# A post-norm decoder layer on one core: attention's six middle groups written out instead of looped, and the second group's query weight split earlier on GpSimd

## The chip, the core and the metric

The kernel runs on one core of a Trainium2 chip. A core has TensorE (matmuls, with its weight loads), VectorE, ScalarE, GpSimd and the DMA queues; here nearly every DMA is issued by SyncE. Each engine runs its own list of instructions in order, and the engines wait for one another through semaphores. The metric is the device time of one launch in microseconds (us), the median over several runs.

## What is computed

Cut to what matters, the reference is one decoder layer with a norm behind each of three parts:

```python
x = layernorm(x + mamba_scan(x))            # x: 2 x 256 x 512
x = layernorm(x + cross_attention(x, ctx))  # ctx: 2 x 512 x 512
x = layernorm(x + experts_top2(x))          # 8 experts of 512 x 512, relu

def cross_attention(latents, context):
    kv = concat([context, latents])                   # 768 rows per batch
    q = rms_norm(latents @ Wq) ; k = rms_norm(kv @ Wk) ; v = kv @ Wv
    # 32 query heads, 8 key/value heads, head size 128: 8 groups of 4 heads
    probs = softmax(q @ k.T / sqrt(128))
    return (probs @ v) @ Wo
```

## The kernel before

**Stages.** The scan comes first, with the keys and values of the context on TensorE beside it; then the keys and values of the latents; then attention; then the experts. Every float32 matrix is held as a high and a low float16 part, and each product is three float16 matmul passes (hi x hi, hi x lo, lo x hi). To split a matrix is two operations: a rounding copy (the high part) and a subtraction (the low part).

**Attention.** It runs over 8 groups, one for each key/value head, and each group has 16 slots: 4 query heads times 4 tiles of 128 query rows. What each engine does in a slot is a hand-written order, `slot(g, s, ph, ...)`, of which there is one version for each of GpSimd, ScalarE, VectorE and TensorE. In slot s TensorE makes the scores of tile s (`scores`, L1294 for the context's keys, L1299 for the latents'), then at some slots a larger job of 12 matmuls, then the product of the probabilities of six slots ago with the values (`values`, L1320). The larger jobs are an output projection (`wo_job`, L1279, slots 6 to 9, not in group 0) or a query projection (`q_job`, L1256). The query projections of a group's heads 0 and 1 are made ahead, in slots 10 and 14 of the group before; those of heads 2 and 3 in slots 2 and 4 of the group itself.

VectorE takes the maximum of a tile of scores (L983), the reciprocal of the last row sum (L978), the negated bias (`negb`, L994) and the low part of the probabilities (`p_low`, L963). Behind a query projection it also makes the low part of q (`q_low`, L952), before the maximum of the next slot. ScalarE makes the exponential (L722), the high part of the probabilities (`p_high`, L702), and behind a query projection the high part of q (L691) and its square (L694). SyncE transposes the probabilities by DMA and loads weights.

**GpSimd in attention.** Its `slot` holds only two kinds of work. `cq_of` (L480) is a power of -0.5, the inverse root of a head's mean square; the one for head 3 of the group is at slot 5. It waits for VectorE's `ssq` (L957), and VectorE uses its result from slot 12 on. `w_piece` (L416 and L418) splits a quarter of a weight: a quarter of the next group's query weight at each of slots 5, 6, 7 and 8 (`A_AT`), a quarter of this group's output weight at slots 11, 12, 14 and 15 (`B_AT`). The slot numbers fix only the order on GpSimd: nothing holds a piece back to its slot but what it waits for itself. Piece 0 of the query weight waits until the four query projections that read the weight's old contents are done, the last of them in TensorE's slot 4. TensorE's `q_job` for the next group's head 0, in slot 10, waits for all four pieces. SyncE's next load of a query weight, in its slot 9, waits for them too.

**The loop.** Group 0 (`first=True`) and group 7 (`final=True`) are written out. Groups 1 to 6 are a hardware loop of two rounds with three groups in its body (L497, L736, L1014, L1371), on each of the four engines. In its body, group numbers in semaphore counts and in addresses come from registers. TensorE's body of three groups has over 3,000 weight loads and matmuls. The experts are a loop of three rounds on each engine, whose TensorE body has 96 matmuls with as many weight loads (L1428, loop at L1434). SyncE's list is written out in full in both kernels.

Of the kernel before, what the change touches and what calls it, by code (L numbers as in the profile page):

```python
# [20 lines left out]
KVH, HD, GRP = 8, 128, 4  # L21
# [3 lines left out]
SLOTS = GRP * TT  # L25
# [3 lines left out]
Q_NEXT, Q_THIS = {10: 0, 14: 1}, {2: 2, 4: 3}  # L29
SS_NEXT, SS_THIS = {12: 0, 15: 1}, {3: 2, 5: 3}  # L30
A_AT, B_AT = (5, 6, 7, 8), (11, 12, 14, 15)
A_LD, B_LD = (9, 10, 11, 12), (0, 1, 2, 3)
RING = 4
NE = 8
# [17 lines left out]
def decoder_layer(nc, xT, pieces, wx, wdt, dtb, alog, dskip, qnw, knw, wa, wb,  # L52
                  wg, bg, be, scratch, out):
    ctx = ExitStack()
    with ctx:
# [285 lines left out]
        def _(pool):  # L341
# [10 lines left out]
            def waited():  # L352


                pool.sem_inc(S["pool_waited"], 1)
# [52 lines left out]
            def w_piece(s, i, c, free=None):  # L408

                if free:  # L410
                    pool.wait_ge(*free)
                f, w, ld, h, sp_ = ((wA_f, wA, "a_ld", "a_hi", "a_split"), (wB_f, wB, "b_ld", "b_hi", "b_split"))[s]
                if c == 0:
                    pool.wait_ge(S[ld], 64 * i + 64)
                    waited()
                pool.tensor_scalar(w[0][:, c, :], f[:, c, :], 1.0, 1.0, ALU.mult, ALU.mult).then_inc(S[h], 1)  # L416
                pool.wait_ge(S[h], 4 * i + c + 1)
                last = pool.tensor_tensor(w[1][:, c, :], f[:, c, :], w[0][:, c, :], ALU.subtract)  # L418
                if c == HC - 1:
                    last.then_inc(S[sp_], 1)  # L420
# [55 lines left out]
            def cq_of(n):  # L476

                h = n[1]
                pool.wait_ge(S["ss_read"], 4 * n[0] + h + 1)
                pool.tensor_tensor(cq[:, h, :], ssq[:, h, :], half[:, 0:TT], ALU.pow).then_inc(S["cq_done"], 1)  # L480
# [4 lines left out]
            def slot(g, s, ph, first=False, final=False):  # L485
                if s in SS_THIS:
                    cq_of((g, SS_THIS[s]))
                if s in SS_NEXT and not final:
                    cq_of((g + 1, SS_NEXT[s]))
                if s in A_AT:  # L490
                    w_piece(0, g + 1, A_AT.index(s), (S["q_mm"], 4 * g + 4) if s == A_AT[0] else None)
                if s in B_AT:
                    w_piece(1, g, B_AT.index(s), (S["wo_mm"], 4 * g) if s == B_AT[0] and not first else None)

            for s in range(SLOTS):
                slot(0, s, 0, first=True)
            with pool.Fori(0, 2) as i:  # L497
                for k in range(3):
                    for s in range(SLOTS):
                        slot(3 * i + 1 + k, s, 1 + k)  # L500
            for s in range(SLOTS):
                slot(KVH - 1, s, 1, final=True)
            ln_rstd(2)
# [15 lines left out]
        def _(act):  # L519
# [126 lines left out]
            for Q in range(QUARTERS):  # L646
                j, c = divmod(Q, NCH)
# [56 lines left out]
            def o_high(n, s, free=None):  # L704
                act.wait_ge(S["pv_done"], n - LAG + 1)
                if free:
                    act.wait_ge(*free)
                act.activation(oT[0][:, (s // 4 - 2) % 4, :], PO[:, :], ACT.Copy).then_inc(S["o_hi"], 1)

            def slot(g, s, ph, first=False, final=False):  # L710
                n = SLOTS * g + s
                if s % 4 == 1 and not (first and s < 9):
                    o_high(n, s, (S["wo_mm"], 4 * g) if s == 9 and not first else None)
                act.wait_ge(S["negb_done"], n + 1)
                if s in SS_THIS:
                    act.wait_ge(S["ss_read"], 4 * g + SS_THIS[s] + 1)
                if s in SS_NEXT and not final:
                    act.wait_ge(S["ss_read"], 4 * g + 4 + SS_NEXT[s] + 1)
                if not (first and s < RING):
                    act.wait_ge(S["p_lo"], n - RING + 1)  # L720
                h, t = s // 4, s % 4
                act.activation(Pb[s % RING], ring(ph + s)[0], ACT.Exp, scale=cq[:, h, t:t + 1],  # L722
                               bias=negb[:, s:s + 1], accum_out=lsum[:, s:s + 1]).then_inc(S["exp_done"], 1)
                if not (first and s == 0):
                    p_high(g, s, first)
                if s + 1 in Q_THIS and not (first and s + 1 == 2):
                    q_evac(g, Q_THIS[s + 1])
                if s + 1 in Q_NEXT and not final:
                    q_evac(g + 1, Q_NEXT[s + 1])
# [3 lines left out]
                q_evac(0, h, q0b[h], first=True)  # L733
            for s in range(SLOTS):
                slot(0, s, 0, first=True)
            with act.Fori(0, 2) as i:  # L736
                for k in range(3):
                    for s in range(SLOTS):
                        slot(3 * i + 1 + k, s, 1 + k)
            for s in range(SLOTS):  # L740
                slot(KVH - 1, s, 1, final=True)

# [32 lines left out]
        def _(dve):  # L775
# [142 lines left out]
            for Q in range(QUARTERS):  # L918
                j, c = divmod(Q, NCH)
# [60 lines left out]
            def slot(g, s, ph, first=False, final=False):  # L980
                n = SLOTS * g + s
                dve.wait_ge(S["s_mm"], n + 1)
                dve.reduce_max(mx[:, s:s + 1], ring(ph + s)[0], AX.X).then_inc(S["mx_done"], 1)  # L983
                if not (first and s == 0):
                    recip(n, s)
                if s in SS_THIS:
                    ss_evac(g, SS_THIS[s], ring(ph + s)[3])
                if s in SS_NEXT and not final:
                    ss_evac(g + 1, SS_NEXT[s], ring(ph + s)[3])
                if s % 4 == 0:  # L990
                    dve.wait_ge(S["cq_done"], 4 * g + s // 4 + 1)
                dve.wait_ge(S["mx_done"], n + 1)

                dve.scalar_tensor_tensor(negb[:, s:s + 1], mx[:, s:s + 1], -1.0, cq[:, s // 4, s % 4:s % 4 + 1],  # L994
                                         ALU.mult, ALU.mult).then_inc(S["negb_done"], 1)
                if s % 4 == 1 and not (first and s < 9):
                    o_low(4 * g + s // 4 - 1, (s // 4 - 2) % 4)
                if not (first and s < 2):
                    p_low(n, s)
                if s + 1 in WO_AT and not first:  # L1000
                    wo_add(g - 1, WO_AT.index(s + 1))
                if s + 1 in Q_THIS and not (first and s + 1 == 2):
                    q_low(g, Q_THIS[s + 1])
                if s + 1 in Q_NEXT and not final:
                    q_low(g + 1, Q_NEXT[s + 1])
# [5 lines left out]
                    ss_evac(0, h - 1, q0b[h - 1])  # L1011
            for s in range(SLOTS):
                slot(0, s, 0, first=True)
            with dve.Fori(0, 2) as i:  # L1014
                for k in range(3):
                    for s in range(SLOTS):
                        slot(3 * i + 1 + k, s, 1 + k)
            for s in range(SLOTS):
                slot(KVH - 1, s, 1, final=True)
            END = SLOTS * KVH  # L1020
# [89 lines left out]
        def _(pe):  # L1110
# [79 lines left out]
            for Q in range(QUARTERS):  # L1190
                j, c = divmod(Q, NCH)
                r, at = divmod(Q - KV_FROM, 4)
# [132 lines left out]
            def slot(g, s, ph, first=False, final=False):  # L1325
                n = SLOTS * g + s
                if first and s == 2:
                    pe.wait_ge(S["ss_read"], 2)
                ss = None
                if s in SS_THIS:  # L1330
                    ss = (g, SS_THIS[s])
                if s in SS_NEXT and not final:
                    ss = (g + 1, SS_NEXT[s])
                scores(g, s, n, first, ph, ss)
                if s in WO_AT and not first:
                    t = WO_AT.index(s)
                    if t == 0:
                        pe.wait_ge(S["q_lo"], 4 * g + 4)
                    else:
                        pe.wait_ge(S["wo_add"], 4 * g - 4 + t)  # L1340
                    wo_job(g - 1, t)
                if s in Q_THIS and not (first and s == 2):
                    pe.wait_ge(S["q_lo"], 4 * g + Q_THIS[s])
                    q_job(g, Q_THIS[s])
                if not final:
                    if s in Q_NEXT:
                        pe.wait_ge(S["q_lo"], 4 * g + 4 + Q_NEXT[s])
                        if Q_NEXT[s] == 0 and not first:
                            pe.wait_ge(S["wo_add"], 4 * g)
                        q_job(g + 1, Q_NEXT[s])  # L1350
                if first and s == LAG:
                    pe.wait_ge(S["q_lo"], 3)
                if not (first and s < LAG):
                    values(g, s, first)
# [13 lines left out]
                pe.wait_ge(k_tx[blk], 16 * (CT + TT))  # L1368
            for s in range(SLOTS):
                slot(0, s, 0, first=True)  # L1370
            with pe.Fori(0, 2) as i:  # L1371
                for k in range(3):
                    for s in range(SLOTS):
                        slot(3 * i + 1 + k, s, 1 + k)
            for s in range(SLOTS):
                slot(KVH - 1, s, 1, final=True)

# [114 lines left out]
```

## Time and profile before

| | us |
|---|---|
| runs of the kernel before | 810.66 (median of 3; 810.35 to 811.58) |
| the profiled execution: its own time | 813.08 |
| the profiled execution: its span | 811.3 |
| TensorE busy with matmuls, share of the span | 733.5 (90%) |
| VectorE busy | 598.1 (74%) |
| ScalarE busy | 473.6 (58%) |
| GpSimd busy | 393.5 (48%) |
| groups 0 to 7 of attention begin at | 243.1, 288.1, 345.2, 402.0, 463.7, 522.5, 579.4, 636.3 |

The span runs from the first instruction recorded to the last; the profiled execution's own time is 1.8 us more than that. TensorE is busy nearly all the time, but matmuls are pipelined, so a busy share is not a share of its peak. A place where TensorE waits inside attention is therefore more telling than the shares.

### The profile page before, as it was taken

How to read it: one execution, taken by the hardware profiler on the slowest of the kernel's cores; microseconds unless marked ns; L12 is line 12 of the kernel's file. 1: busy time of each engine (PE TensorE's matmuls, PEld its weight loads, DVE VectorE, ACT ScalarE, POOL GpSimd, SP SyncE). 2: the span in 40 equal slices, each digit the busy share in tenths (PEclk: the TensorE clock that was granted, in tenths of full speed). 3: DMA queues.
4: the chain of work that ended last, by engine and by line, in shares of the span. 5: the costliest groups of instructions: out<-in, count | busy, mean ns of one | idle time of the engine just before them, and what ended most of it. 6: DMA issues, size and time to landing. Idle time of an engine off the chain costs nothing.

```text
span 811.3 us, 15392 instructions
## 1 busy us (share of the span) xinstructions
PE 733.5 (90%) x5448; PEld 451.9 (56%) x5448; DVE 598.1 (74%) x997; ACT 473.6 (58%) x1054; POOL 393.5 (48%) x347
## 2 busy tenths in 40 slices
PE   4469888889998899999999799999999998889995
PEld 2136444454455566765766575766766666554442
DVE  4988999994337876777876766876877868457665
ACT  4875687664546775675774665764855756223221
POOL 2799999945213524315324305323341354048881
PEclk8788999999999999999999999999999999999999
DMA  7802542115355797786886956886985987811311
GB/s 230 351 1 47 157 83 44 36 27 140 43 143 144 131 170 157 143 167 127 155 163 120 171 106 124 164 166 108 188 148 106 185 163 131 175 53 57 100 52 52
DMA packets 246459, 101.92 MB, mean 126 GB/s; under 512 B 230049, under 2 KB 230113, under 8 KB 245489
## 3 DMA queue, kind: packets, MB, share of 16 engines
q1 hardware_dynamic: 244432, 100.76, 58.8%
q8 instruction: 45, 0.74, 0.4%
q10 hardware_dynamic: 1952, 0.19, 0.2%
q14 instruction: 30, 0.24, 0.1%
HBM read 43.18 MB, written 1.11 MB: 55 GB/s over the span
## 4 chain that ended last, share of the span: by engine, by line
PE 50%; DVE 29%; issue 9%; ACT 6%; POOL 3%; DMA 1%; ACTq 1%; DVEq 0%; POOLq 0%
PE SR L1428 9%; PE POG L1279 9%; PE POG L1320 8%; DVE SR L870 7%; DVE mx L983 6%; PE POG L1256 5%; PE SR L1294 5%; PE SR L1130 4%; PE SR L1299 3%; PE POG L1130 3%; DVE RA L963 2%; DVE negb L994 2%; PE SR L1265 2%; ACT RB L722 1%; DVE RB L963 1%
## 5 line engine op out<-in xcount | busy, mean ns | idle before, releaser
L722 ACT ACTIVATE RB<-SR,negb,cq 128x768 f32<-128x768 f32 x128 | 126.7, 990 | 135.9 <-DVE negb L994 134.9
L480 POOL TENSOR_TENSOR cq<-ssq,half 128x4 f32<-128x4 f32 x32 | 33.2, 1038 | 236.7 <-DVE ssq L957 236.7
L418 POOL TENSOR_TENSOR RB<-RB 128x512 f16<-128x512 f32 x96 | 135.8, 1415 | 8.0
L983 DVE TENSOR_REDUCE mx<-SR 128x1 f32<-128x768 f32 x128 | 121.3, 948 | 5.7 <-PE SR L1299 5.7
L1294 PE MATMUL SR<-kTc,RA 128*128 (+1 forms) x384 | 105.2, 383 | 5.7 <-issue 4.5
L1320 PE MATMUL POG<-RA,RB 128*128 128x128 f16 x768 | 106.2, 220 | 0.0
L1320 PE MATMUL POG<-RA,Vc_hi 128*128 128x128 f16 x1024 | 93.3, 220 | 6.7 <-DVE RA L968 3.8
L416 POOL TENSOR_SCALAR RB<-RB 128x512 f16<-128x512 f32 x96 | 65.0, 677 | 55.5 <-PE POG L1279 41.4
L1320 PEld LDWEIGHTS POG<-RA,Vc_hi 128*128 (+1 forms) x1024 | 72.9, 98 | 25.0 <-issue 7.2
L1256 PE MATMUL POG<-RB 128*128 128x512 f16 x360 | 83.9, 383 | 2.6 <-POOL RB L418 2.6
L1428 PE MATMUL SR<-RB 128*128 128x512 f16 x384 | 83.5, 379 | 2.8 <-DVE RB L897 1.7
L1279 PE MATMUL POG<-RB,RA 128*128 128x512 f16 x336 | 77.1, 379 | 0.0
L399 POOL TENSOR_TENSOR RB<-RB,Vc_lo 128x1024 f32<-128x1024 f32 x32 | 74.9, 2353 | 0.6
L870 DVE TENSOR_TENSOR_SCAN SR<-SR,RB 128x1024 f32<-128x1024 f32 x32 | 73.2, 2288 | 1.3 <-POOL RB L399 0.8
L963 DVE SCALAR_TENSOR_TENSOR RA<-RB,rl,RA 128x768 f16<-128x768 f32 x64 | 68.6, 1071 | 1.0 <-ACT RA L702 0.6
L963 DVE SCALAR_TENSOR_TENSOR RB<-RB,rl 128x768 f16<-128x768 f32 x64 | 68.2, 1066 | 1.1 <-ACT RB L702 1.1
L952 DVE SCALAR_TENSOR_TENSOR RA<-POG,qkw,RA 128x512 f16<-128x512 f32 x30 | 22.5, 751 | 59.5 <-ACT RA L694 59.5
L1428 PEld LDWEIGHTS SR<-RB 128*128 128x128 f16 x384 | 37.3, 98 | 47.9 <-issue 3.5
L1299 PE MATMUL SR<-RB,RA 128*128 (+1 forms) x384 | 63.4, 274 | 0.0
L1320 PEld LDWEIGHTS POG<-RA,RB 128*128 (+1 forms) x768 | 59.5, 98 | 0.2
L702 ACT ACTIVATE RB<-RB,rl 128x768 f16<-128x768 f32 x64 | 59.1, 923 | 0.5 <-DMA RA<-RB 0.5
L702 ACT ACTIVATE RA<-RB,rl 128x768 f16<-128x768 f32 x64 | 59.2, 925 | 0.0
(145 smaller groups left out, 1295.6 us busy)
## 6 DMA issues: line engine op xcount, KB each, us to landing
RB<-wa SPq DMA_DIRECT2D x48, 256.0 KB, 4.4
RB<-wb SPq DMA_DIRECT2D x48, 256.0 KB, 4.3
RB<-scratch SPq DMA_DIRECT2D x16, 512.0 KB, 5.9
kTc<-pieces SPq DMA_DIRECT2D x4, 1024.0 KB, 9.0
RA<-be SPq DMA_DIRECT2D x1, 2048.0 KB, 7.9
RB<-xT SPq DMA_DIRECT2D x4, 256.0 KB, 3.8
Vc_hi<-pieces SPq DMA_DIRECT2D x1, 1024.0 KB, 18.0
RB<-pieces SPq DMA_DIRECT2D x1, 1024.0 KB, 19.9
```

Of the source, the lines that this page charges most:

```text
L418: last = pool.tensor_tensor(w[1][:, c, :], f[:, c, :], w[0][:, c, :], ALU.subtract)
L702: act.activation(phl[r][:, 0:KL], Pb[(s - 1) % RING], ACT.Copy, scale=rl[:, k:k + 1]).then_inc(S["p_hi"], 1)
L722: act.activation(Pb[s % RING], ring(ph + s)[0], ACT.Exp, scale=cq[:, h, t:t + 1], bias=negb[:, s:s + 1], accum_out=lsum[:, s:s + 1]).then_ ...
L870: dve.tensor_tensor_scan(scn[c % 2], scn[c % 2], W[c], 0.0, ALU.mult, ALU.add).then_inc(S["h_ready"], 1)
L963: dve.scalar_tensor_tensor(phl[r][:, KL:2 * KL], Pb[r], rl[:, k:k + 1], phl[r][:, 0:KL], ALU.mult, ALU.subtract).then_inc(S["p_lo"], 1)
L983: dve.reduce_max(mx[:, s:s + 1], ring(ph + s)[0], AX.X).then_inc(S["mx_done"], 1)
L1256: last = pe.matmul(bank[:, :], wA[w][:, c, h * HD:(h + 1) * HD], xh[a][:, c, :], start=(m == 0), stop=(m == 11))
L1279: last = pe.matmul(bank[:, :], oT[a][:, h, t * P:(t + 1) * P], wB[w][:, h, :], start=(h == 0 and (a, w) == PASS[0]), stop=(h == GRP - 1 an ...
L1294: pe.matmul(at_c, q[a][:, h, t * P:(t + 1) * P], kTc[w][:, g, b * SC:(b + 1) * SC], start=(m == 0), stop=(m == 2))
L1299: last = pe.matmul(at_x, q[a][:, h, t * P:(t + 1) * P], kTx[w][:, g, b * KX:(b + 1) * KX], start=(m == 0), stop=(m == 2))
L1320: last = pe.matmul(PO[:, t * P:(t + 1) * P], v, pt[r][:, a * KT + k, :], start=(m == 0), stop=(m == 3 * KT - 1))
L1428: last = pe.matmul(fbank[t], xh[a][:, c, t * P:(t + 1) * P], w[l][:, c, :], start=(m == 0), stop=(m == 11))
```

## The change

On GpSimd, ScalarE, VectorE and TensorE the two rounds of three groups become a Python loop that writes out groups 1 to 6, with constants in place of registers; `ph`, the position in the ring of score banks, takes the same values (1, 2, 3, 1, 2, 3). And in group 0 alone the four pieces of group 1's query weight are put at slots 3, 3, 4, 4 instead of 5, 6, 7, 8 of GpSimd's order. Within a slot `cq_of` comes before the pieces, so all four now stand between the root of head 2 (slot 3) and that of head 3 (slot 5), where they stood behind the latter.

```diff
--- before.py
+++ after.py
@@ -29,6 +29,7 @@
 Q_NEXT, Q_THIS = {10: 0, 14: 1}, {2: 2, 4: 3}
 SS_NEXT, SS_THIS = {12: 0, 15: 1}, {3: 2, 5: 3}
 A_AT, B_AT = (5, 6, 7, 8), (11, 12, 14, 15)
+A_FIRST = (3, 3, 4, 4)
 A_LD, B_LD = (9, 10, 11, 12), (0, 1, 2, 3)
 RING = 4
 NE = 8
@@ -487,17 +488,17 @@
                     cq_of((g, SS_THIS[s]))
                 if s in SS_NEXT and not final:
                     cq_of((g + 1, SS_NEXT[s]))
-                if s in A_AT:
-                    w_piece(0, g + 1, A_AT.index(s), (S["q_mm"], 4 * g + 4) if s == A_AT[0] else None)
+                for c, at in enumerate(A_FIRST if first else A_AT):
+                    if s == at:
+                        w_piece(0, g + 1, c, (S["q_mm"], 4 * g + 4) if c == 0 else None)
                 if s in B_AT:
                     w_piece(1, g, B_AT.index(s), (S["wo_mm"], 4 * g) if s == B_AT[0] and not first else None)
 
             for s in range(SLOTS):
                 slot(0, s, 0, first=True)
-            with pool.Fori(0, 2) as i:
-                for k in range(3):
-                    for s in range(SLOTS):
-                        slot(3 * i + 1 + k, s, 1 + k)
+            for g in range(1, KVH - 1):
+                for s in range(SLOTS):
+                    slot(g, s, 1 + (g - 1) % 3)
             for s in range(SLOTS):
                 slot(KVH - 1, s, 1, final=True)
             ln_rstd(2)
@@ -733,10 +734,9 @@
                 q_evac(0, h, q0b[h], first=True)
             for s in range(SLOTS):
                 slot(0, s, 0, first=True)
-            with act.Fori(0, 2) as i:
-                for k in range(3):
-                    for s in range(SLOTS):
-                        slot(3 * i + 1 + k, s, 1 + k)
+            for g in range(1, KVH - 1):
+                for s in range(SLOTS):
+                    slot(g, s, 1 + (g - 1) % 3)
             for s in range(SLOTS):
                 slot(KVH - 1, s, 1, final=True)
 
@@ -1011,10 +1011,9 @@
                     ss_evac(0, h - 1, q0b[h - 1])
             for s in range(SLOTS):
                 slot(0, s, 0, first=True)
-            with dve.Fori(0, 2) as i:
-                for k in range(3):
-                    for s in range(SLOTS):
-                        slot(3 * i + 1 + k, s, 1 + k)
+            for g in range(1, KVH - 1):
+                for s in range(SLOTS):
+                    slot(g, s, 1 + (g - 1) % 3)
             for s in range(SLOTS):
                 slot(KVH - 1, s, 1, final=True)
             END = SLOTS * KVH
@@ -1368,10 +1367,9 @@
                 pe.wait_ge(k_tx[blk], 16 * (CT + TT))
             for s in range(SLOTS):
                 slot(0, s, 0, first=True)
-            with pe.Fori(0, 2) as i:
-                for k in range(3):
-                    for s in range(SLOTS):
-                        slot(3 * i + 1 + k, s, 1 + k)
+            for g in range(1, KVH - 1):
+                for s in range(SLOTS):
+                    slot(g, s, 1 + (g - 1) % 3)
             for s in range(SLOTS):
                 slot(KVH - 1, s, 1, final=True)
```

## Rows read from the trace of the kernel before

**Rows 1.** The page: span, and part 1, busy us (share) and instructions.

```profile
span 811.3 us, 15392 instructions
PE 733.5 (90%) x5448; PEld 451.9 (56%) x5448; DVE 598.1 (74%) x997; ACT 473.6 (58%) x1054; POOL 393.5 (48%) x347
```

**Rows 2.** TensorE's loop branches by line: count, min/median/max ns, first and last start.

```profile
L1371 PEldq COMPARE_BRANCH  x2: 83/2565/5047, 458.1 to 635.5; - x2
L1434 PEldq COMPARE_BRANCH  x3: 76/222/233, 757.0 to 798.4; - x3
```

**Rows 3.** Timeline of TensorE, first matmuls of groups 2 to 6 (start, us, [idle before]).

```profile
345.15 0.81 PE L1294 MATMUL SR<-kTc,RA 128*128 x3
...
402.02 0.59 PE L1294 MATMUL SR<-kTc,RA 128*128 x2
...
463.65 1.03 PE L1294 MATMUL SR<-kTc,RA 128*128 x2 [4.47 <-issue]
...
522.48 0.59 PE L1294 MATMUL SR<-kTc,RA 128*128 x2
...
579.37 0.81 PE L1294 MATMUL SR<-kTc,RA 128*128 x3
```

**Rows 4.** Windows: PE, PEld, DVE, ACT, POOL busy, granted clock, DMA share, GB/s.

```profile
345.10:402.00 56.90, 56.35 (x516) 38.25 (x514) 42.72 (x81) 36.82 (x61) 20.93 (x20) 1.00 0.79 144
458.00:464.00 6.00, 1.53 (x21) 1.21 (x20) 3.64 (x9) 3.81 (x6) 2.77 (x3) 0.88 1.18 209
464.00:469.50 5.50, 5.50 (x33) 3.72 (x32) 2.16 (x4) 1.90 (x3) 0.00 (x0) 0.51 0.57 102
```

**Rows 5.** Timeline of TensorE, group 0: query jobs of slots 4, 10 and 14, and around.

```profile
249.91 2.75 PE L1256 MATMUL POG<-RB 128*128 128x512 f16 x12
...
265.52 0.49 PE L1299 MATMUL SR<-RB,RA 128*128 128x256 f16 x3
268.62 4.10 PE L1256 MATMUL POG<-RB 128*128 128x512 f16 x12 [2.61 <-POOL RB L418]
...
281.28 2.75 PE L1256 MATMUL POG<-RB 128*128 128x512 f16 x12
```

**Rows 6.** Timeline of GpSimd, group 0: roots of heads 2 and 3, then the pieces.

```profile
251.41 1.78 POOL L480 TENSOR_TENSOR cq<-ssq,half 128x4 f32<-128x4 f32 x1 [5.49 <-DVE ssq L957]
258.40 1.01 POOL L480 TENSOR_TENSOR cq<-ssq,half 128x4 f32<-128x4 f32 x1 [5.22 <-DVE ssq L957]
...
260.09 1.15 POOL L418 TENSOR_TENSOR RB<-RB 128x512 f16<-128x512 f32 x1
...
266.74 1.73 POOL L418 TENSOR_TENSOR RB<-RB 128x512 f16<-128x512 f32 x1
```

**Rows 7.** Timeline of VectorE, group 0: maxima of slots 4 to 9, and what is between.

```profile
255.18 0.95 DVE L983 TENSOR_REDUCE mx<-SR 128x1 f32<-128x768 f32 x1
...
257.25 0.95 DVE L983 TENSOR_REDUCE mx<-SR 128x1 f32<-128x768 f32 x1
...
260.31 0.94 DVE L994 SCALAR_TENSOR_TENSOR negb<-mx,cq 128x1 f32<-128x1 f32 x1
261.18 1.45 DVE L963 SCALAR_TENSOR_TENSOR RA<-RB,rl,RA 128x768 f16<-128x768 f32 x1
...
267.39 0.94 DVE L983 TENSOR_REDUCE mx<-SR 128x1 f32<-128x768 f32 x1
```

**Rows 8.** Timeline of ScalarE, group 0: behind slot 9's exponential, the query evacuation.

```profile
269.54 0.92 ACT L702 ACTIVATE RA<-RB,rl 128x768 f16<-128x768 f32 x1
272.76 0.69 ACT L691 ACTIVATE RA<-POG,qkw 128x512 f16<-128x512 f32 x1 [2.29 <-PE POG L1256]
```

**Rows 9.** Timeline of VectorE: the low parts of q behind TensorE's slots 10 and 14.

```profile
274.03 0.75 DVE L952 SCALAR_TENSOR_TENSOR RA<-POG,qkw,RA 128x512 f16<-128x512 f32 x1 [2.92 <-ACT RA L694]
...
285.89 0.75 DVE L952 SCALAR_TENSOR_TENSOR RA<-POG,qkw,RA 128x512 f16<-128x512 f32 x1 [1.58 <-ACT RA L694]
```

**Rows 10.** Timeline of ScalarE, group 0: evacuation behind slot 14's query job.

```profile
284.63 0.67 ACT L691 ACTIVATE RA<-POG,qkw 128x512 f16<-128x512 f32 x1
```

## The prediction

> **What bounds the kernel now.** The page's first lines come first: TensorE is busy 90% of a span of 811.3 us, no other engine over 74% [rows 1]. So the question in attention is where TensorE stands still. Read in order of time, the first matmuls of groups 2 to 6 give the length of a group: 56.87, 61.63, 58.83 and 56.89 us for groups 2 to 5 [rows 3]. Groups 2 and 5 show what a group costs when nothing is wrong; in group 2 TensorE has matmuls in flight for 56.35 us of 56.90 [rows 4]. The two long ones, 3 and 4, lie on either side of the loop's back edge. There the view of TensorE's branches has a compare-and-branch of 5047 ns at 458.1 (the other one of that line, at 635.5, leaves the loop and takes 83 ns) [rows 2], and group 4's first matmul stands behind 4.47 us of idle time that nothing released ("issue") [rows 3]. After it the granted clock is 0.51 of full speed for some 5.5 us, which is the 1.2 GHz level of 1.2 and 2.4 [rows 4]: before it fell TensorE had stood still for those 4.47 us.
>
> The other stop is in group 0. Its slot-10 query job begins at 268.62, 2.61 us late, released by GpSimd's last piece, and then needs 4.10 us where the same 12 matmuls take 2.75 elsewhere [rows 5]. GpSimd began the pieces only behind the root of head 3, which waited 5.22 us for its sum and ended at 259.4 [rows 6]. The weight's old contents were free since 252.7, when slot 4's query job ended (249.91 + 2.75) [rows 5].
>
> **The loop, part 1.** What it removes: one taken back edge on each of four engines, one set-up and one exit, and the register operations in the body. What it adds: code, which is fetched in line.
>
> Back edge on TensorE: two groups around it take 61.63 + 58.83 = 120.46 us, two plain ones 2 x 56.88 = 113.76. The difference is **6.7 us**; it holds the branch and the slow clock behind it, less what the slots behind catch up. It lies wholly on the path, since VectorE and ScalarE have no scores to read meanwhile. I take it whole, since the same work stands in both groups and only the branch is between them. The least it could be is the idle time alone, 4.5 us; the most is 5.0 for the branch and 2.7 for 5.5 us at half clock, 7.7.
>
> Back edges of VectorE, ScalarE and GpSimd: nothing, they lie beside TensorE's. If TensorE's alone were gone they might show, but all four go together.
>
> Registers: group 0 has none and the loop has them, and no row has a wait that names them. They can be worth no more than TensorE's idle time in a plain group, 56.90 - 56.35 = 0.55 us, six times: 3.3 us. The least is nothing. The near end is the likely one, since TensorE's matmuls are back to back for all but that time; I take 0.3, as a guess near that end.
>
> Instruction fetch in straight code: the loop body is itself over 3,000 TensorE instructions of straight code and its plain groups run at 56.88 us, so I add 0. The bound above is one further stall like the back edge's.
>
> One row of the Trainium skill speaks against part 1: "Advanced Engine Details and Errata", Control Flow Timing, gives some 108 ns for a compare-and-branch. By that figure the back edge would be worth 0.1 us and part 1 nearly nothing. The experts' loop fits it roughly (median 222 ns) [rows 2]; attention's back edge does not, and I go by its row.
>
> **The earlier split, part 2.** No operation, wait or DMA is added. Moved are eight GpSimd operations, in group 0 only, past one root. Piece 0 waits for slot 4's query job, over at 252.7; GpSimd comes to it at 253.2, behind the root of head 2 (251.41 + 1.78) [rows 6], so that wait holds up next to nothing. Queued behind the four pieces is now the root of head 3. They take about 8.5 us, so it ends near 263; VectorE first needs it in slot 12, which comes after 274, so 10 us of cover stand over it. SyncE's next weight load sits behind slot 9's transposition and starts no earlier; no other queue is passed.
>
> What TensorE gains looks like 2.6 + 1.35 = 4.0 us: the stall, and the slow clock behind it. But its query job would then end at about 265.9 + 2.6 = 268.5 [rows 5], and who comes next is late: ScalarE is in slot 9's `p_high` until 270.45 [rows 8]. From there L691 and L694 and then `q_low` follow; in the rows that stretch is 274.03 - 272.76 = 1.27 [rows 8, 9]. So `q_low` begins at 271.7 instead of 274.03, which is 2.3 us. From that `q_low` to the next one at 285.89 [rows 9] the pace is VectorE's and ScalarE's, not TensorE's: the query job of slot 14 ends at 283.9 [rows 5], and ScalarE takes it up at 284.63 without idle time, as soon as its own work lets it [rows 10]. So what VectorE gains is what counts, and 2.3 of the 4.0 is left.
>
> Against it stands the port. While GpSimd splits, VectorE is slower: the bias of slot 6 takes 0.94 beside a subtraction that ends as it does (260.09 + 1.15) [rows 6, 7], and `p_low` behind it 1.45. Between the maxima of slots 4 and 5 lie 2.07 us; five slots at that pace are 10.35, but the maximum of slot 9 comes 12.21 us after that of slot 4 [rows 7]: the four pieces cost VectorE 1.86. Earlier, piece 0 falls in VectorE's wait for q (free), the other three cost some 1.5 (0.8 for a bias that waits and 0.35 for each of two further slots, which is how the 1.86 divides less one slot), and GpSimd, free sooner, brings the first output-weight piece into these slots as well (0.35 to 0.86). Together 1.9 to 2.4, so slot 9 comes 0 to 0.5 later than now; I take 0.2. **Part 2: 2.3 - 0.2 = 2.1 us.** Its lower end is about -0.4 (below), its upper end 4.0.
>
> **The sum.** 6.7 + 0.3 + 2.1 = 9.1 us. The profiled execution's own time is 813.1 (span 811.3), so its like would be 804.0. The median of the runs shown, 810.66, lies 2.4 below it; taken from that, **801.6 us**.
>
> **The rivals.**
> A, *the port eats part 2.* Each of the three remaining pieces and the output piece blocks VectorE for a whole 1.15 us: 4.6 instead of 1.86, so slot 9 comes 2.7 later and part 2 loses 0.4. Time: 810.66 - 7.0 + 0.4 = 804.1. For it: the bias that waited out a subtraction. Against: four pieces cost 1.86 in all, under 0.5 each. The Trainium skill ("SBUF — State Buffer", two separate sides) has such a rule, an exclusive lock in which the loser blocks for the whole instruction; the bias agrees, the average does not.
> B, *TensorE's whole gain is kept*, if VectorE's lag is caught up before it binds: 810.66 - 7.0 - 4.0 = 799.7. Against: slot 14's evacuation without idle time.
> C, *slower.* The code behind the loop moves, and the experts' back edges, now 222 ns at the median, become misses like attention's. There are two taken ones, at 6.7 us each with the slow clock: 13.4 - 9.1 = 4.3 slower, 815.0. It decides where the body's first instructions are no longer held when the branch is taken. Against: that body has 96 matmuls, attention's over 1,500 (three groups of 516) [rows 4].
> D, *the 5.0 us are no matter of the branch* but of code that comes late anyway, and the stall stays somewhere in the straight list: 810.66 - 2.4 = 808.3. By the skill's figure for a branch this is where it should end. Against: no plain group has such a gap.
>
> **How the numbers follow.** The forecast 0.63, A 0.16, B 0.13, C 0.04, D 0.04. The forecast's own spread is 0.8 for part 1's registers, 0.5 for the back edge and 1.0 for part 2. The range takes in A and B with a little beyond: 798.8 to 804.9. A measurement of this kernel can tell about 0.2%, 1.6 us. All but C end faster by more than that: faster 0.95, same 0.01, slower 0.04.
>
> **What would show it.** In the new trace: no branch and no idle time at group 4's start, all groups 1 to 6 within 0.3 of 56.9, the granted clock 1.00 through them; in group 0, pieces from 253.2, slot 10's query job right behind its scores at full clock, `q_low` near 271.9, and groups 1 on 2.1 earlier. The prediction is wrong if TensorE shows a wait for "issue" of microseconds anywhere in groups 1 to 6, if `q_low` comes later than 273 or before 270.5, or if an expert branch takes over 1 us.

## The result, and the profile of the changed kernel

The changed kernel takes **805.04 us** (median of 6 runs, 803.71 to 805.86), the kernel before 812.02 (6 runs, among them the three shown above, 810.35 to 812.95). The ratio is 0.9919, with a 95% interval of 0.9906 to 0.9932: by it the changed kernel is 6.6 us faster (5.5 to 7.6); the medians differ by 7.0. The forecast was 801.6 with 798.8 to 804.9, a gain of 9.1. The direction and the places were right, the size was too large, and the starting point, 810.66, lay 1.4 below the median of six.

The profiled execution of the changed kernel took 804.72 us, 8.4 less than that of before (813.08). Its page begins:

```profile
span 802.9 us, 14634 instructions
...
PE 729.3 (91%) x5448; PEld 450.4 (56%) x5448; DVE 592.9 (74%) x997; ACT 473.5 (59%) x1054; POOL 394.8 (49%) x347
```

The same matmuls are there and 758 fewer instructions: 796 register operations and 12 moves and branches went, 50 separate waits came. TensorE's timeline (start, us, [idle before]) has group 0 first, then the first matmuls of groups 2 to 6:

```profile
254.13 1.05 PE L1264 MATMUL SR<-ones,RA 128*128 128x1 f32 x8 [1.15 <-ACT RA L695]
255.04 0.80 PE L1298 MATMUL SR<-RB,RA 128*128 128x256 f16 x3
...
265.90 0.40 PE L1319 MATMUL POG<-RA,Vc_hi 128*128 128x128 f16 x4 [1.79 <-DMA RA<-RB]
...
267.89 2.75 PE L1255 MATMUL POG<-RB 128*128 128x512 f16 x12
...
342.84 0.81 PE L1293 MATMUL SR<-kTc,RA 128*128 128x512 f16 x3
...
399.65 0.81 PE L1293 MATMUL SR<-kTc,RA 128*128 128x512 f16 x3
...
456.47 0.81 PE L1293 MATMUL SR<-kTc,RA 128*128 128x512 f16 x3
...
513.28 0.81 PE L1293 MATMUL SR<-kTc,RA 128*128 128x512 f16 x3
...
570.10 0.81 PE L1293 MATMUL SR<-kTc,RA 128*128 128x512 f16 x3
```

Groups 2 to 5 now last 56.81, 56.82, 56.81 and 56.82 us, where they lasted 56.87, 61.63, 58.83 and 56.89 [rows 3]. The idle 4.47 us at group 4's start are gone, and nothing stands in their place. By first matmuls, groups 1 to 6 were 348.26 us (288.08 to 636.34) and are 340.91 (286.01 to 626.92): 7.35 less. The windows (busy time of five engines, granted clock, DMA share, GB/s) show what is left of TensorE's idle time in a plain group, 56.80 - 56.31 = 0.49 against 0.55 before [rows 4], and a low clock in group 0 (0.51 of full speed, the 1.2 GHz level of 1.2 and 2.4) that the kernel before did not have there:

```profile
342.80:399.60 56.80, 56.31 (x516) 38.18 (x514) 42.68 (x81) 36.81 (x61) 20.94 (x20) 1.00 0.78 150
255.00:258.50 3.50, 3.50 (x20) 2.31 (x20) 3.46 (x5) 1.91 (x3) 3.33 (x4) 0.51 0.04 7
```

Of TensorE's branches only the experts' are left, as short as before [rows 2] (count, min/median/max ns):

```profile
L1432 PEldq COMPARE_BRANCH  x3: 76/213/235, 748.6 to 790.0; - x3
```

Group 0 answers to rows 5 to 10. GpSimd's timeline:

```profile
251.08 1.78 POOL L481 TENSOR_TENSOR cq<-ssq,half 128x4 f32<-128x4 f32 x1 [5.49 <-DVE ssq L957]
252.84 0.62 POOL L417 TENSOR_SCALAR RB<-RB 128x512 f16<-128x512 f32 x1
253.54 1.15 POOL L419 TENSOR_TENSOR RB<-RB 128x512 f16<-128x512 f32 x1
...
259.60 1.74 POOL L419 TENSOR_TENSOR RB<-RB 128x512 f16<-128x512 f32 x1
261.30 1.01 POOL L481 TENSOR_TENSOR cq<-ssq,half 128x4 f32<-128x4 f32 x1
...
263.00 1.16 POOL L419 TENSOR_TENSOR RB<-RB 128x512 f16<-128x512 f32 x1
```

VectorE's:

```profile
254.85 0.95 DVE L983 TENSOR_REDUCE mx<-SR 128x1 f32<-128x768 f32 x1
...
255.91 0.62 DVE L994 SCALAR_TENSOR_TENSOR negb<-mx,cq 128x1 f32<-128x1 f32 x1
256.46 1.45 DVE L963 SCALAR_TENSOR_TENSOR RB<-RB,rl 128x768 f16<-128x768 f32 x1
...
258.89 1.42 DVE L963 SCALAR_TENSOR_TENSOR RB<-RB,rl 128x768 f16<-128x768 f32 x1
...
263.21 0.96 DVE L994 SCALAR_TENSOR_TENSOR negb<-mx,cq 128x1 f32<-128x1 f32 x1
...
267.08 0.95 DVE L983 TENSOR_REDUCE mx<-SR 128x1 f32<-128x768 f32 x1
...
271.96 0.75 DVE L952 SCALAR_TENSOR_TENSOR RA<-POG,qkw,RA 128x512 f16<-128x512 f32 x1 [1.65 <-ACT RA L695]
...
283.82 0.75 DVE L952 SCALAR_TENSOR_TENSOR RA<-POG,qkw,RA 128x512 f16<-128x512 f32 x1 [1.58 <-ACT RA L695]
```

ScalarE's:

```profile
269.53 0.93 ACT L703 ACTIVATE RA<-RB,rl 128x768 f16<-128x768 f32 x1
270.68 0.69 ACT L692 ACTIVATE RA<-POG,qkw 128x512 f16<-128x512 f32 x1 [0.22 <-PE POG L1255]
```

The pieces follow the root of head 2 at once, and slot 10's query job waits for no piece. From the maximum of slot 4 to that of slot 9 are 12.23 us, 12.21 before [rows 7]: over these slots VectorE pays the same for GpSimd's work, only the shares fall elsewhere (a bias of 0.62 in slot 4, one of 0.96 in slot 7 beside the output weight's piece). `q_low` comes at 271.96, and attention had begun 0.33 us earlier in this execution (TensorE's first scores at 242.81 against 243.14), so the gain there is 274.03 - 0.33 - 271.96 = 1.74. The next `q_low` stands 11.86 us behind it, as before [rows 9]. Group 0 lasts 43.2 us instead of 44.9.

Where the shares fall matters for TensorE. In the kernel before, the low part of slot 3's probabilities is a VectorE operation that runs beside no piece and is done 16.3 us after attention began:

```profile
258.37 1.04 DVE L963 SCALAR_TENSOR_TENSOR RB<-RB,rl 128x768 f16<-128x768 f32 x1
```

Here it takes 1.42 us and is done at 17.5. SyncE issues its transposition 1.2 us later than before, and that then takes 5.5 us to land, not 3.8. For it TensorE waits 1.79 us in front of slot 9's `values`, where it did not wait before.

So attention gave 7.35 + 1.74 = 9.1 us in this pair of executions, the forecast's sum to a tenth. That agreement is luck: the loop gave 0.35 more than its 7.0 and the split 0.36 less than its 2.1. The pair as a whole differs by 8.4, since what lies behind attention's last scores took 0.8 longer, and the medians differ by 7.0. That gap was the question.

### The profile page after: what moved, and what is told of

It reads as the page before. It is cut to its first block, busy times and chain, and to the rows that moved or that the text cites. A ratio compares the mean times of both kernels' runs of the same rounds, so it can differ in the third digit from the quotient of the medians.

```text
span 802.9 us, 14634 instructions
## 1 busy us (share of the span) xinstructions
PE 729.3 (91%) x5448; PEld 450.4 (56%) x5448; DVE 592.9 (74%) x997; ACT 473.5 (59%) x1054; POOL 394.8 (49%) x347
## 4 chain that ended last, share of the span: by engine, by line
PE 47%; DVE 30%; ACT 8%; issue 6%; POOL 5%; DMA 3%; SPq 1%; ACTq 0%; DVEq 0%; POOLq 0%
PE SR L1426 9%; PE POG L1278 9%; DVE mx L983 6%; PE POG L1319 6%; PE POG L1255 5%; DVE SR L870 5%; DVE RA L963 4%; PE SR L1293 4%; PE POG L1129 3%; DVE negb L994 2%; DVE RB L963 2%; PE SR L1129 2%; PE SR L1298 2%; POOL RB L400 2%; PE SR L1264 2%
## 5 line engine op out<-in xcount | busy, mean ns | idle before, releaser
L1293 PE MATMUL SR<-kTc,RA 128*128 128x512 f16 x384 | 104.4, 381 | 0.9 <-ACT RB L723 0.9
L1319 PEld LDWEIGHTS POG<-RA,Vc_hi 128*128 128x128 f16 x1024 | 72.7, 98 | 26.7 <-issue 7.3
L963 DVE SCALAR_TENSOR_TENSOR RA<-RB,rl,RA 128x768 f16<-128x768 f32 x64 | 65.9, 1030 | 0.6 <-ACT RA L703 0.6
L1298 PE MATMUL SR<-RB,RA 128*128 128x256 f16 x384 | 63.4, 274 | 0.0
L1319 PEld LDWEIGHTS POG<-RA,RB 128*128 128x128 f16 x768 | 59.1, 98 | 0.0
```

The costliest lines, as they stand in the source:

```text
L963: dve.scalar_tensor_tensor(phl[r][:, KL:2 * KL], Pb[r], rl[:, k:k + 1], phl[r][:, 0:KL], ALU.mult, ALU.subtract).then_inc(S["p_lo"], 1)
L1293: pe.matmul(at_c, q[a][:, h, t * P:(t + 1) * P], kTc[w][:, g, b * SC:(b + 1) * SC], start=(m == 0), stop=(m == 2))
L1319: last = pe.matmul(PO[:, t * P:(t + 1) * P], v, pt[r][:, a * KT + k, :], start=(m == 0), stop=(m == 3 * KT - 1))
```

## The experiments

**Theories.** S: the terms are as large as this pair shows them, and the rest is spread between executions. V: the terms themselves differ between executions, because the low clock behind each of TensorE's two stops does, and the one profile of before was a high one. T: the change costs something behind attention every time (from the last slot's scores to the first expert it took 26.5 us, 25.7 before). "Low clock" is below a stretch with a granted clock of 0.50 or 0.51, the 1.2 GHz level. Runs 1 to 10 were timed beside the kernel before; 11 and 12 are single executions.

**1. The kernel before, unchanged.**

> The kernel before, unchanged. Theory S (the sizes of the prediction's terms are right as this one pair of profiled executions shows them, 7.4 us for groups 1 to 6 and 1.7 for group 0, and what is missing in the time is spread between executions): ratio 1.000 within its interval; in the new trace groups 3 and 4 are again 6.7 us longer than two plain ones. Theory V (the back edge's price differs between executions, because the stretch at half clock behind it does): ratio 1.000 too, but groups 3 and 4 are longer by another sum, between 4 and 6.7 us, with a shorter or no low-clock stretch behind the branch.

811.63 us (12 runs, 809.90 to 816.17), ratio 1.0009 (0.9990 to 1.0029). Its profiled execution took 809.91, and its stops are smaller. Its branch, timeline and windows:

```profile
L1371 PEldq COMPARE_BRANCH  x2: 83/2268/4452, 456.3 to 631.9; - x2
```

```profile
268.04 2.75 PE L1256 MATMUL POG<-RB 128*128 128x512 f16 x12 [2.61 <-POOL RB L418]
...
400.16 0.81 PE L1294 MATMUL SR<-kTc,RA 128*128 x3
...
461.20 1.46 PE L1294 MATMUL SR<-kTc,RA 128*128 x3 [3.88 <-issue]
...
518.90 0.81 PE L1294 MATMUL SR<-kTc,RA 128*128 x3
```

```profile
456.00:461.10 5.10, 1.32 (x21) 1.12 (x19) 3.79 (x9) 3.81 (x6) 2.24 (x3) 1.00 1.03 192
461.10:464.50 3.40, 3.30 (x20) 2.37 (x21) 1.12 (x3) 0.00 (x0) 0.54 (x1) 0.50 0.90 178
```

The branch is 4.45 us instead of 5.05, the half clock behind it lasts 3.4 us, and groups 3 and 4 together 518.90 - 400.16 = 118.74 instead of 120.46. Slot 10's query job has its wait of 2.61 but takes 2.75 instead of 4.10: no low clock. This is what theory V said. Of the 3.2 us between the same kernel's two profiled executions (813.08 and 809.91), 1.72 lie at the back edge and 1.3 in group 0 (43.6 instead of 44.9); the rest, 0.6 before attention and 0.3 the other way behind it, nearly cancels.

**2. The changed kernel, unchanged.**

> The changed kernel, unchanged. Theory S: ratio 0.989 to 0.992, groups 1 to 6 again 56.8 us each, and the stretch between attention's last slot and the first expert near 25.7 us as before, since the 0.8 us it was longer is a late transposition that comes and goes. Theory T (the change costs something behind attention, every time): the stretch is 26.5 us again, and the transpositions behind the last slot are late again.

803.68 us (6 runs, 802.20 to 806.44), ratio 0.9901 (0.9875 to 0.9928): 8.0 us faster than the runs of the kernel before made beside it (811.83, 23 runs). Groups 1 to 6 last 56.82 or 56.83 each. From the last slot to the first expert it took 24.7 us. Theory T falls. The wait for slot 3's transposition is there again, with 1.68 us.

**3. The loop written out, the split at its old slots** (`A_FIRST = A_AT`).

```diff
-A_FIRST = (3, 3, 4, 4)
+A_FIRST = A_AT
```

> The loop written out, the query weight split at its old slots. Theory S: 6.7 to 7.4 us faster than before, about 804.7 against 812.0 (ratio 0.9915); group 0 lasts 45.0 us with the wait for GpSimd's last piece. Theory V: less, 5 to 6 us on the mean (ratio 0.993 to 0.994). Were most of the gain the split's, it would be near 0.998.

804.11 us (6 runs), ratio 0.9905 (0.9880 to 0.9930): 7.7 us faster (5.7 to 9.7). Group 0 lasted 43.7 us, not 45.0: no low clock behind the wait for GpSimd in this execution. The interval holds S's 6.7 to 7.4 and just reaches V's 5 to 6: this run alone does not decide between them. Nor can its time be told from the changed kernel's 805.04 and 803.68, so what the split adds rests on run 4 and on the profiles of group 0.

**4. The earlier split alone, the loop kept.**

```diff
+A_FIRST = (3, 3, 4, 4)
...
-                if s in A_AT:
-                    w_piece(0, g + 1, A_AT.index(s), (S["q_mm"], 4 * g + 4) if s == A_AT[0] else None)
+                for c, at in enumerate(A_FIRST if first else A_AT):
+                    if s == at:
+                        w_piece(0, g + 1, c, (S["q_mm"], 4 * g + 4) if c == 0 else None)
```

> The earlier split alone, the loop kept. Theory S: 1.7 to 2.1 us faster (ratio 0.9975 to 0.998), group 0 43.3 us. Theory V says the same of this run. If the dip of the clock that the changed kernel's trace has at 255 to 258 us comes of the earlier split, it stands here again and the gain stays under 2; if the port eats the gain, ratio 1.000.

810.11 us (12 runs, 809.51 to 811.95), ratio 0.9979 (0.9962 to 0.9996): 1.7 us (0.3 to 3.1). Group 0 lasted 43.1 us, with half clock again from 255.8 to 259.2, and with 1.61 us of wait for slot 3's transposition, whose operation on VectorE took 1.42 us again. The back edge: branch 4.60, groups 3 and 4 together 118.6 us.

**5. Only TensorE's loop written out.** The other three engines keep `Fori`, and the split is the old one.

```diff
-            with pe.Fori(0, 2) as i:
-                for k in range(3):
-                    for s in range(SLOTS):
-                        slot(3 * i + 1 + k, s, 1 + k)
+            for g in range(1, KVH - 1):
+                for s in range(SLOTS):
+                    slot(g, s, 1 + (g - 1) % 3)
```

> Only TensorE's loop is written out; GpSimd, ScalarE and VectorE keep theirs, and the split is the old one. Theory H (each engine's back edge misses by itself, and the others' lie hidden beside TensorE's): VectorE and ScalarE now stall 3 to 5 us at their own back edge near 461 us, TensorE waits for them, and the kernel gains only 1 to 3 us over before. Theory P (only TensorE's body is too long to be held, the others' are not): it is as fast as with all four written out and the old split, ratio 0.9905.

810.52 us (12 runs), ratio 0.9989 (0.9972 to 1.0005): 0.9 us (at most 2.3), of the 7.7 that all four together give. VectorE's timeline and its branches show why:

```profile
460.84 1.04 DVE L963 SCALAR_TENSOR_TENSOR RA<-RB,rl,RA 128x768 f16<-128x768 f32 x1
465.61 0.96 DVE L983 TENSOR_REDUCE mx<-SR 128x1 f32<-128x768 f32 x1 [3.73 <-issue]
```

```profile
L1014 DVEq COMPARE_BRANCH  x2: 55/59/63, 460.9 to 634.7; - x2
L1014 DVEq FUSED_REGOPS  x2: 92/92/92, 290.3 to 465.5; - x2
```

The scores for that maximum were complete by 460.4. VectorE's branch is shown as 63 ns, and its next operation comes 3.73 us late, released by nothing. The register operation that begins the body shows where the time goes: it stands at 465.5, 4.54 us after the branch. ScalarE and GpSimd do not stall so:

```profile
L736 ACTq COMPARE_BRANCH  x2: 40/47/54, 461.2 to 634.9; - x2
L736 ACTq FUSED_REGOPS  x2: 68/71/74, 290.4 to 461.5; - x2
```

ScalarE's body begins 0.29 us after its branch, GpSimd's 0.17. So theory H holds for VectorE and fails for ScalarE, which it had stalling too. In the kernel before VectorE's stall is just as long (branch at 460.7, body at 465.3), but it ends before the first scores behind TensorE's own stall are complete, for which VectorE's next maximum waits until 465.8. The other engines' back edges cost nothing only so long as TensorE's stands over VectorE's. By this profile groups 3 and 4 together last 116.85 us, still 3.2 more than in the changed kernel, with no low clock behind the stall. In this execution group 0 took 46.2 us: slot 10's query job needed 5.28 us for its 12 matmuls, a third length.

**6. The other three written out, TensorE's loop kept.** The same edit for `pool`, `act` and `dve`, against the kernel before.

> The loops of GpSimd, ScalarE and VectorE written out, TensorE's kept, the old split. Both theories: TensorE's branch is still 4.4 to 5.1 us, groups 3 and 4 together 4.8 to 6.7 us over two plain ones, ratio 0.999 to 1.000. If the wide spread of the kernel before (809 to 816 us) comes from the other engines' back edges, this one's runs stay within 3 us of each other; if from TensorE's, they spread as before.

811.42 us (12 runs, 809.36 to 816.33), ratio 1.0004 (0.9984 to 1.0024). Branch 4.74 us, groups 3 and 4 together 119.0. The runs spread as the kernel's before, which speaks against these three engines' back edges as the source of the spread. VectorE's stall is gone here and nothing is gained, so before it was wholly covered.

**7. One piece ahead of the root, three behind it**, the loop written out.

```diff
-A_FIRST = (3, 3, 4, 4)
+A_FIRST = (3, 5, 5, 5)
```

> The changed kernel with one piece of the query weight ahead of the root and three behind it (slots 3, 5, 5, 5). Theory D (the early pieces slow VectorE by the port in slots 4 to 6, TensorE then stands still there and its clock falls to half, which gives back 1.4 us of the gain): no low clock at 255 us, slots 5 and 6 take 3.3 and 2.0 us, group 0 lasts 42.9 to 43.2 us; time within 0.5 us of the changed kernel. Rival (the gain of four ahead is that the pieces end early): slot 10 waits for GpSimd until some 266.2, group 0 at 43.3 or more.

803.60 us (5 runs), ratio 0.9895 (0.9873 to 0.9918). Group 0 lasted 42.6 us, better than expected, with no low clock near 255. TensorE's timeline has slot 10's job 0.18 us late, which costs nothing:

```profile
266.11 2.75 PE L1255 MATMUL POG<-RB 128*128 128x512 f16 x12 [0.18 <-POOL RB L419]
```

In time it cannot be told from the changed kernel. Slot 3's operation on VectorE took 1.04 us here, its transposition landed in 3.6, and the 1.8 us wait in slot 9 is gone. So of this and theory D's low clock, both of which went, either may have given the 0.5 us of group 0.

**8. The same, and group 0's first output-weight piece held back** until slot 10's query job is done.

```diff
-w_piece(1, g, B_AT.index(s), (S["wo_mm"], 4 * g) if s == B_AT[0] and not first else None)
+w_piece(1, g, B_AT.index(s), None if s != B_AT[0] else (S["q_mm"], 5) if first else (S["wo_mm"], 4 * g))
```

> As the last one, and group 0's first piece of the output weight waits for slot 10's query job, so that it falls in VectorE's wait for q. By the port's price (0.9 us of a bias in slot 7) group 0 is 0.5 to 0.9 us shorter than in the last run, 42.2 to 42.6 us, no low clock there, and the time 0.5 to 1 us below the changed kernel's. If the query job of slot 10 binds instead, group 0 is as long as in the last run.

804.95 us (6 runs), ratio 0.9913 (0.9892 to 0.9933). Neither the 0.5 to 1 us below the changed kernel came, nor a shorter group 0: it lasted 42.6 us again. VectorE's stretch from slot 4 to slot 9 was 0.37 shorter (11.86), but the low clock near 255 was back, from 254.9 to 258.3, though only one piece had gone ahead, in VectorE's wait for q. So it does not hang on pieces that slow VectorE, as theory D of run 7 had it, and group 0 is no longer with it than run 7's without it. That leaves the late transposition as the likelier source of the 0.5 us; the held piece differs too, so this is not shown. This execution spent 28.3 us between the last slot's scores and the first expert, 4 us more than run 7's; TensorE's timeline there waits for the transposed probabilities:

```profile
688.06 0.40 PE L1319 MATMUL POG<-RA,Vc_hi 128*128 128x128 f16 x4 [2.21 <-DMA RA<-RA]
```

**9 and 10. Group 7's loads of an expert weight behind the last transposition**, once on run 7's kernel, once on the kernel before.

```diff
-                if s in A_LD:
+                if s in A_LD and g < KVH - 1:
...
             w_whole(1, KVH)
+            w_whole(0, KVH + 1)
             w_whole(1, KVH + 1)
```

> One piece ahead of the root, and group 7's four loads of an expert weight are issued behind the last transposition instead of between the transpositions of slots 9 to 12. Theory E (the time behind attention's last slot, 24.3 to 28.3 us in ten profiles, differs because these loads and the last transpositions share the DMA engines): the stretch is 24 to 24.5 us, and the time 1 to 2 us below one piece ahead alone (803.6), with runs within 2.5 us of each other. Rival: the transpositions are late by themselves, stretch and spread stay.

> The kernel before, with only those four loads moved behind the last transposition. Theory E: 1 to 2 us faster than before (ratio 0.998), the stretch 24 to 24.5 us, and runs no longer spread from 809 to 816. Theory B (the spread of the kernel before is the back edge's own, whose code arrives now sooner, now later): the slowest runs are still over 4 us above the fastest.

On run 7's kernel: 803.68 us (6 runs, 800.93 to 804.75), ratio 0.9894 (0.9868 to 0.9920), the same as without; the stretch was 24.3 us in both. Theory E had expected 1 to 2 us less, and runs within 2.5 us of each other: both missed. On the kernel before: 810.37 (12 runs, 807.95 to 812.31, beside 809.95 to 815.37 of the kernel before, run beside it), ratio 0.9981 (0.9964 to 0.9997), stretch 23.8. Here the gain of 1.5 us (0.2 to 2.9) is as theory E had it, so it has one run for it and one that missed, though there the stretch was short to begin with. Theory B's mark, slowest over 4 us above fastest, was reached by a hair (4.36). Its execution had the longer low clock at the back edge (120.2 us for groups 3 and 4) and the middle length in group 0 (44.9).

**11 and 12. Two more profiles of the kernel before.**

> A further profile of the unchanged kernel before, for the back edge's price. Groups 3 and 4 together over two plain ones: theory V, 4.8 to 5.3 us with 3.4 us of low clock behind the branch, as in three of the four looks; 6.7 us with 6.8 us of low clock would make the first profile the usual case.

> One more profile of the unchanged kernel before, for how often each size occurs. Seven profiles with a back edge on TensorE or with the late split show two levels: groups 3 and 4 together 4.8 to 5.4 us over two plain ones with 3.4 us of low clock, or 6.4 to 6.7 with 6.8 us; group 0 at 43.7 us, or at 45.0 with a low clock behind its stall. This one should fall on one of the levels for each, and its time follow them: 809.9 to 811 us with both low, 812 to 813 with both high.

The first took 810.90 us: groups 3 and 4 118.8, group 0 43.7, the shorter length of both. The second took 814.78 us: 119.0, but group 0 46.2, the third length, and 1.6 us more in the experts, behind a low clock at 721.5. The window over its slot-10 query job:

```profile
267.40:274.30 6.90, 5.87 (x20) 2.60 (x21) 3.41 (x5) 3.43 (x6) 2.62 (x3) 0.51 0.70 132
```

The expectation knew only two lengths for group 0 and missed: one stop alone, at its third length, and the experts made the slowest profile of all.

**The profiles together** (us, by first weight loads, which in group 0 of the first two give 45.0 and 43.7 where the matmuls give 44.9 and 43.6; for groups 3 and 4 where TensorE has its loop; runs 7, 8 and 9, with one piece ahead, had 42.6 in group 0):

| | groups 3 + 4 | low clock behind | group 0, old split | group 0, all four ahead |
|---|---|---|---|---|
| before, first profile | 120.46 | 6.8 | 45.0 | |
| before, runs 1, 11, 12 | 118.74, 118.80, 119.00 | 3.4 each | 43.7, 43.7, 46.2 | |
| runs 4, 6, 10 | 118.61, 119.04, 120.23 | 3.4, 3.4, 6.8 | 43.7 (6), 44.9 (10) | 43.1 (4) |
| runs 3, 5 | | | 43.7, 46.2 | |
| changed kernel, run 2 | | | | 43.3, 43.1 |
| mean | 119.27 | | 44.62 | 43.15 |

Against two groups of the changed kernel (113.64) the back edge is worth 5.6 us on the mean, 5.0 to 5.4 in five of seven and 6.6 or more in two. The split is worth 44.62 - 43.15 = 1.5, from 0.5 to 3.0. With 0.5 for the other four groups (227.8 before, 227.3 after) the sum is **7.6 us**. The two comparisons measured 6.6 (5.5 to 7.6) and 8.0 (5.8 to 10.1).

**What passes during the stall.** The trace has a kind of DMA packet called "instruction". In the 5.0 us of TensorE's branch in the first profile there is one, on queue 8 (packets, MB, share):

```profile
q8 instruction: 1, 0.02, 1.3%
```

All seven profiles with TensorE's loop have such a packet of 16 KB there, 1.9 to 2.5 us behind the branch's start, latest in the first profile, whose branch is the longest. In all seven profiles with VectorE's loop one of 8 KB, on queue 14, stands 2.3 to 2.7 us behind VectorE's branch, and the body begins 4.3 to 4.8 us behind it. Between ScalarE's or GpSimd's branch and the start of its body there is none.

## Why the prediction missed

**The terms, one by one.** Back edge: forecast 6.7, "taken whole" from the one profile; five of seven profiles show 5.0 to 5.4 (4.8 to 5.3 against the loop's own plain groups, 113.76), the mean is 5.6. This is the step that failed most, 1.1 of the 1.5 us between the forecast's 9.1 and the profiles' 7.6. The text gave 4.5 to 7.7 as its bounds, but took the value of one execution where the clock stayed low for 6.8 us; that the same stop could leave it low for 3.4, and the branch itself take 4.45 to 5.05, was not reckoned with. Registers: forecast 0.3, measured 0.05 to 0.25 a group, 0.5 over the four groups without the back edge, within the bounds. Fetch in straight code: 0, and 0 it was. The other engines' back edges: nothing while all go together, right; run 5 measured what they cost when TensorE's alone goes, and only VectorE's stalls.

**Part 2.** In the pair compared, 1.74 against 2.1. The mechanism was right to the place: ScalarE takes up the query job at 270.68, the next `q_low` keeps its distance of 11.86 us. Two things were short of it. The forecast took slot 9's `p_high` as 0.2 late; counted from attention's start it ended 0.33 later than before (269.53 + 0.33 against 269.54), though VectorE's maximum of slot 9 was only 0.02 late. And ScalarE then waited 0.22 us for TensorE, whose query job the forecast had ended 2 us before it was needed. That job was late by the wait of 1.79 us for slot 3's transposition. It is no chance: all three profiles with four pieces ahead have it (1.79, 1.68, 1.61), those with one ahead do not. The text priced the pieces' cost to VectorE only up to the maximum of slot 9, and did not follow it through `p_low` and the transposition to TensorE. With both, 2.3 - 0.33 - 0.22 = 1.75.

Besides, the pair's profile of before had a low clock behind its stop: of the old split's eight profiles four have no low clock behind the stop (group 0 at 43.7), and against those the earlier split gains 0.5 us, not 2.1. The term's mean is 1.5.

**The sum and its starting point.** The terms came from an execution of 813.08, and their sum was taken whole from a median of 810.66. The text saw the 2.4 us between the two and carried them over as if they lay elsewhere. They did not: against run 1's profile, 1.7 of the execution's surplus stood at the back edge and 1.3 in group 0, in the very stops that were being priced. Counted in the executions without the longer low clock, and on the mean of all, the terms are 5.0 to 5.6 and 0.3 for the loop and 0.5 to 1.5 for the split, 5.8 to 7.4 together, so 803.3 to 804.9. The rest is the sample: three runs of before had their median 1.4 us under that of six. How the measured time fell against the range is near chance as well: the same changed kernel's next six runs had a median of 803.68, inside it.

**The rivals.** A (the port eats part 2) and B (TensorE's whole 4.0 kept) did not come: slot 9's maximum came when it did before, and `q_low` followed ScalarE. A's 804.1 is the nearest to the measured time, but its mechanism is not what the trace shows. C (the experts' back edges miss) did not: 213 ns at the median. D (the stall stays) did not, and with it falls the figure of "Advanced Engine Details and Errata", Control Flow Timing, in the Trainium skill for a back edge this long: 4.45 to 5.05 us in seven profiles against its 108 ns. A rule that fits better is on another page of the Trainium skill, "Runtime: NRT & Kernel Launch", Instruction fetch mechanics: a taken branch whose target is no longer held must fetch it by DMA first. The trace agrees on both sides: the body of over 3,000 instructions stalls, the experts' body of some 200 does not, and each stall has its "instruction" packet. No run here shortened a body, and length as recorded does not order the engines: ScalarE's body has 351 recorded instructions and does not stall at its start, VectorE's has 338 and does. What each engine holds was not measured here.

**What stays open.** Why the clock falls for 6.8 us behind one stop and 3.4 or nothing behind another like it. With all four pieces ahead it fell near 255 in all three profiles, with one ahead in one of three, with the old split in none of eight; before each fall TensorE had stood 1.15 us for ScalarE in slot 5, but it stands so in all of them. What that low clock costs is not known either; beside run 7, run 8 shows no cost. Nor is it settled how much of the spread behind attention is the weight loads'.

## What to carry to other kernels

Price a stall in several profiles, not in one: what follows it (here the clock) can weigh as much as what it is, and where the one profile lies above the median of the runs, look for the surplus first in the very stops that are to be removed. A hardware loop with a long body can cost a stall of 4 to 5 us at each back edge (here on TensorE and VectorE, not on ScalarE and GpSimd), and such stalls hide one another; look for each at the first instruction of the body, and take them out together. When a stall on one engine goes, follow the next engine in line to see how much of it is left: of TensorE's 4.0 us ScalarE and `q_low` passed on 1.7. And follow what the moved work slows: one VectorE operation done 1.2 us later came back as a wait of 1.8 us on TensorE.

## What the runs showed of the hardware

- A compare-and-branch back over 3,000 TensorE instructions took 4.45 to 5.05 us, one over some 200 took 212 to 235 ns, one not taken 76 to 83 ns. On VectorE the branch itself is recorded with 63 ns, and the body's first instruction stands 4.3 to 4.8 us behind it; on ScalarE 0.29, on GpSimd 0.17.
- Each of these stalls holds one DMA packet of kind "instruction": 16 KB 1.9 to 2.5 us behind TensorE's branch, 8 KB 2.3 to 2.7 us behind VectorE's (seven profiles each).
- TensorE's granted clock behind the same 2.61 us stop, in the same code: full in four profiles, half for 3.4 us in two, half for 6.8 us in two. The 12 matmuls behind it took 2.75, 4.0 to 4.1 and 5.28 us.
- A VectorE operation of some 0.15 us on one column takes up to 0.97 when it meets a GpSimd subtraction, yet the row of pieces cost VectorE the same 1.9 us over slots 4 to 9 in all three placements of the query weight's pieces (12.21 to 12.23 us).
